# A new pace table, and six query slots instead of four, for the row maxima of a two-layer attention kernel

### What is the reference?

```python
# x is [1, 2048, 256]; two layers of the same outline
x = x + L0_attention(xn) * silu(L0_ffn(xn))
xn = layernorm(x)
# layer 1 attention: 16 heads of 16, causal, with ALiBi
scores = q @ k.T / sqrt(16) + slope[head] * (key - 2047)
scores = where(causal, scores, lowest)
s = (softmax(scores) @ v) @ Wo + bo      # softmax subtracts the row maximum
# layer 1 ffn: 64 experts, the top 8 for each token, capacity 128 rows
probs = softmax(xn @ router); topw, topi = top_k(probs, 8)
ye[e] = (silu(xe[e] @ gate[e]) * (xe[e] @ up[e])) @ down[e]   # xe: tokens sent to expert e
f[token] = sum over k of topw[token, k] * ye[its row k]
x = x + s * silu(f)
```

### Which lines change?

The number of query slots `NQ` rises from 4 to 6, with two more query loads at the start; each slot is reloaded for the chunk six further on. The schedule of the maxima becomes a table. Until unit 20 it is as before. From there it was 4 maxima per unit up to unit 140; now it is 5 per unit in units 21 to 84 (320 maxima) and 160 maxima in units 85 to 121, about 4.3 per unit, after which there are none. The buffer `gate` is no longer its own tile but a view of the experts' weight buffer `wg`, whose experts are done before `gate` is written.

```diff
--- before.py
+++ after.py
@@ -1075,7 +1075,7 @@
         sb = lambda n, s, d=F32: ctx.enter_context(nc.sbuf_tensor("s_" + n, s, d))
         ps = lambda n, s, d=F32: ctx.enter_context(nc.psum_tensor("s_" + n, s, d))
         sem = lambda n: ctx.enter_context(nc.semaphore("s1_" + n))
-        NQ, NE, EP = 4, 3, 2
+        NQ, NE, EP = 6, 3, 2
         ks = [sb(f"ks{i}", [P, 4, N], BF16) for i in range(2)]
         qs = [sb(f"qs{i}", [P, 4, CH], BF16) for i in range(NQ)]
         PT = sb("PT1", [P, 2, 4, CH])
@@ -1092,7 +1092,7 @@
         th, hid = sb("the", [I, EP, P]), sb("hide", [I, EP, P])
         res = sb("res", [P, 2, EP, D])
         wo, bo = sb("wo1", [P, KT, D]), sb("bo", [P, D])
-        gate = sb("gate1", [P, 2, 2, D])
+        gate = wg[:].rearrange("p u e k i -> p (u e k i)")[:, 0:4 * D].rearrange("p (a t c) -> p a t c", a=2, t=2)
         cT = rows[:, 0:2].rearrange("p u e c -> p u (e c)")
         att = res
         got = mem.xT[:].rearrange("p k (b c) -> p k b c", c=D)
@@ -1117,15 +1117,17 @@
         END = [max(n for n, m in enumerate(MAXES) if m[0] == j) for j in range(len(CHUNKS))]
         BEHIND = 4
         AHEAD = END[1] + 1
-        FAST = FIRST[3] - 3
+        PACE = [(0, FIRST[3] - 3, AHEAD, END[3] + 1), (FIRST[3] - 3, FIRST[8] + 5, END[3] + 1, END[11] + 1),
+                (FIRST[8] + 5, FIRST[12] + 2, END[11] + 1, len(MAXES))]
         PAIRS = E // EP
         AT_E, AT_F = 34, 104
 
         def maxes_by(u):
 
-            if u < FAST:
-                return AHEAD + (END[3] + 1 - AHEAD) * (u + 1) // FAST
-            return min(len(MAXES), END[3] + 1 + 4 * (u + 1 - FAST))
+            for u0, u1, n0, n1 in PACE:
+                if u < u1:
+                    return n0 + (n1 - n0) * (u + 1 - u0) // (u1 - u0)
+            return len(MAXES)
 
         def maxes_at(u):
 
@@ -1221,6 +1223,8 @@
             load_keys(0, CH, N, s["k_in0"])
             load_queries(2)
             load_queries(3)
+            load_queries(4)
+            load_queries(5)
             load_keys(1, 0, N, s["k_in1"])
             load_places(1, s["k_in1"])
             sp.dma_start(wo[:], io["Wo1"].rearrange("(k p) n -> p k n", p=P)).then_inc(s["wo_in"], 16)
```

### What did one profiled run look like?

The page is one execution under the profiler, slowest core; times in us unless marked ns, Lnnn a source line. Parts: engine busy times, 40 slices in busy tenths (PEclk is TensorE's granted clock), DMA queues, the critical chain, the costliest instruction groups (busy, mean ns, idle before and its releaser), DMA issues. The chain is left out here.

```text
span 2519.3 us, 47338 instructions
## 1 busy us (share of the span) xinstructions
PE 2189.7 (87%) x18084; PEld 1410.7 (56%) x18084; DVE 1842.1 (73%) x3823; ACT 1249.7 (50%) x2483; POOL 1195.2 (47%) x1146
## 2 busy tenths in 40 slices
PE   3799999999999999999998999966688999997777
PEld 2467767777777777777775555533223555542332
DVE  7578777787777877778877777749686555567883
ACT  2355655556555565555654444432044555454345
POOL 2476766767667676676765000043775000015661
PEclk8899999999999999999999999987599999999899
DMA  5000000000000000000000000011712744632331
GB/s 207 18 11 6 8 10 7 10 6 7 10 7 10 6 7 10 7 10 6 7 3 0 1 0 0 0 43 75 184 52 56 159 114 127 152 89 78 92 94 38
DMA packets 105846, 109.07 MB, mean 43 GB/s; under 512 B 48387, under 2 KB 95031, under 8 KB 104491
## 3 DMA queue, kind: packets, MB, share of 16 engines
q1 hardware_dynamic: 93482, 82.88, 12.1%
q0 software_dynamic: 12288, 25.21, 3.5%
HBM read 74.26 MB, written 42.14 MB: 46 GB/s over the span
## 5 line engine op out<-in xcount | busy, mean ns | idle before, releaser
L1492 DVE TENSOR_REDUCE s_pmax<-s_MX 128x1 f32<-128x512 f32 (+3 forms) x640 | 365.2, 606 | 181.5 <-PE s_MX L1273 87.1
L504 PE MATMUL O<-PT,v_part 128*128 128x128 f16 x6528 | 425.5, 220 | 42.5 <-DVE PT L602 40.2
L1422 ACT ACTIVATE s_PT<-s_ST 128x1024 f32<-128x1024 f32 (+3 forms) x320 | 278.8, 895 | 359.5 <-PE s_ST L1295 198.7
L678 ACT CAST PT<-T 128x512 f16<-128x512 f32 (+3 forms) x640 | 308.7, 524 | 294.3 <-PE T L496 289.0
L602 DVE TENSOR_TENSOR PT<-T,PT 128x512 f16<-128x512 f32 (+3 forms) x640 | 365.4, 604 | 116.5 <-ACT PT L678 112.1
L504 PEld LDWEIGHTS O<-PT,v_part 128*128 128x128 f16 x6528 | 381.0, 98 | 84.8 <-DVE PT L602 72.0
L459 PE MATMUL S<-k_part,qT 128*128 128x512 f16 (+3 forms) x1932 | 402.9, 349 | 6.5 <-POOLq L381 6.5
L645 ACT ACTIVATE probs<-S,negmax 128x1024 f32<-128x1024 f32 (+7 forms) x386 | 334.0, 870 | 113.1 <-DVE negmax L573 100.8
L496 PE MATMUL T<-ident,probs 128*128 128x128 f32 x2176 | 307.2, 275 | 25.8 <-ACT probs L645 22.2
L1169 POOL DMA_INDIRECT xT<-ye,take x128 | 130.6, 1020 | 404.8 <-DMA ye<-s_res 322.6
L1273 PE MATMUL s_MX<-s_ks,s_qs 102*128 102x512 bf16 (+3 forms) x640 | 227.9, 376 | 97.7 <-DVE s_pmax L1492 75.8
(11 more groups left out here) (210 smaller groups left out, 3588.2 us busy)
## 6 DMA issues: line engine op xcount, KB each, us to landing
xe<-zeros SPq DMA_DIRECT2D x8, 1024.0 KB, 19.2
s_rows<-xe SPq DMA_DIRECT2D x32, 256.0 KB, 3.1
ye<-s_res SPq DMA_DIRECT2D x32, 256.0 KB, 2.2
s_qs<-qd SPq DMA_DIRECT2D x96, 64.0 KB
s_wg<-in_gate SPq DMA_DIRECT2D x32, 192.0 KB, 3.3
s_wu<-in_up SPq DMA_DIRECT2D x32, 192.0 KB, 3.8
s_wd<-in_down SPq DMA_DIRECT2D x32, 192.0 KB, 4.0
s_ks<-kd SPq DMA_DIRECT2D x18, 256.0 KB, 8.8
```

What stands on the lines that cost most here:

```text
L504: ins = pe.matmul(O[:, 0:P], mem.v[x][:, b, :], PT[y][:, (g_at + g) % 4, P * (b - b0):P * (b - b0 + 1)], start=(b == 0 and n == 0), stop=( ...
L678: act.copy(PT[0][:, (g_at + g) % 4, 0:w], T[(g_at + g) % 2][:, 0:w]).then_inc(s["pt_high"], 1)
L1422: act.activation(PT[:, u % 2, 2 * pr:2 * pr + 2, q0:CH], ST[pr][:, :, q0:CH], ACT.Exp).then_inc(s["exp_done"], 1)
L1492: ins = v.tensor_reduce(pmax[:, j % 2, hd, tt, r:r + 1], MX[n % 2][:, 0:w], AX.X, ALU.max)
```

### How long did it take before?

| what | value |
|---|---|
| median of 3 runs | 2522.25 us (2520.82 to 2522.57) |
| profiled execution | 2521.45 us, span 2519.3 us |
| PE busy over the span | 2189.7 us (87%) |
| DVE busy over the span | 1842.1 us (73%) |
| ACT, POOL busy | 1249.7 us (50%), 1195.2 us (47%) |
| row maxima on DVE, L1492 | 640, 606 ns each, 365.2 us |
| their matmul on PE, L1273 | 640, 376 ns each, 227.9 us |
| gather of one row on POOL, L1169 | 128, 1020 ns each, 130.6 us |
| adding one gathered row on DVE, L1547, between 2250 and 2440 us | 483 ns each |

### Did it help?

New time over old: 1.0056, so slower.

The changed kernel takes 2536.9 us (median of 6 runs, 2535.41 to 2537.82) against 2522.41 us for the kernel before (6 runs, 2520.24 to 2525.11): 14.5 us slower, a ratio of 1.0056 with a 95% interval of 1.0043 to 1.0069.

A forecast was written before the change was run, and what follows sets the result against it. DVE and the gathers were taken to limit the late units, PE the experts' units; 22 us late gain less 18 us early cost left 4 us, called 6 with some work in PE's gaps: 2516 us, range 2502 to 2530.

The forecast's parts named there:

- The cost beside the experts, 14 us at 0.25 us each: Experts' units: some 55 more maxima on busy PE, each 0.25 us with mask and weight load, cost 14 us.
- That DVE has room there: Beside the experts: DVE, busy for 183.24 us of 318 us, has room for the added maxima.
- The strongest way to the other side: Experts' stage: fifth maximum waits on two banks, 0.45 us; gathers allow 20 us only; 2533 us. Slower by over 0.2%: 0.22.
- Thirteen maxima ahead of the experts, at 4 us: Units 21 to 33: 13 more maxima at nearly 0.7 us, 9 us; PE's 5.62 us wait leaves 4 us.
- The late gain, 26 us less 4: Late units: freed maxima give 26 us as gathers allow, less 4 us for fuller units 104 to 121: 22 us.
- The balance: Whole of layer 1: late gain 22 us against early cost 18 us leaves 4 us; called 6 us faster.

### Why was the prediction wrong?

The forecast was 2516 us, 6 us faster, in a range of 2502 to 2530 us. The kernel took 2536.9 us against 2522.41 us. The reason is that the maxima moved beside the experts cost more than twice what was reckoned: the experts' stage, from the first to the last hidden layer, grew from 302.7 to 335.4 us. By the schedule 55 more maxima fall in it, so each costs 0.59 us. Half of that is PE's own work, and the other half is PE waiting until DVE has emptied a bank. (For one maximum PE writes a block of scores into one of two PSUM banks and DVE reduces it.)

**The cost beside the experts, 14 us at 0.25 us each: this step failed.** It priced a maximum by PE's work alone, from the step of one matmul to the next. That part was nearly right: PE's busy time in the stage grew by 16.1 us, 0.29 us each. What was left out is that a maximum holds one of two banks until DVE has reduced it, some 0.6 us, while PE fills one in 0.22 us. A fifth maximum per unit makes runs of three with only 0.45 us of other matmuls inside, and PE's waits for DVE there rose from 7.5 to 29.4 us. Of these, 23.8 us stand at the third maximum of a run that begins while DVE is still busy with the experts' hidden layer, and only 1.5 us at the third of the runs in the units between. PE's other waits in the stage shrank, so its idle time grew by 16.6 us. That DVE's reductions cause it was shown by changing only them: with the reductions of that stage over every second column (380 instead of 606 ns in the changed kernel), the stage took 286.8 us with the old schedule and 306.2 with the new one. PE's extra work stayed at 16.1 us and its extra idle time fell from 16.6 to 3.3 us. No run gave the maxima a third bank or put the fifth one elsewhere in the unit, so whether that would save the wait is not shown.

The Trainium skill, "Perfetto Trace Analysis", section "Matmuls", says that independent matmul groups should rotate through different PSUM banks, so that an engine empties one while the next is filled. The trace agrees, and shows that a rotation through two banks hides the reduction only while DVE keeps up: the wait of 0.66 us came at the third maximum in a row, with DVE late from the hidden layer.

**That DVE has room there.** DVE was busy for 177.45 of 302.7 us in this stage before and for 206.72 of 335.4 us after, so there was room on average. It was no answer, because the wait arises within one microsecond and not over the stage.

**The strongest way to the other side** was named rightly in kind, the fifth maximum waiting on the two banks, and taken as too cheap: 0.45 us each and 2533 us, where 0.59 us each and 2536.9 us were measured. Its own terms (4 us ahead of the experts, 55 maxima at 0.45 us, a late gain of 20 us) add up to 2531 us, and with the 4 us taken off the late gain to 2535 us, so the range, which ended at 2530 us, left out the case that it had named.

**Thirteen maxima ahead of the experts, at 4 us.** They cost nothing: the first hidden layer came at 1945.4 us, 1946.5 before. PE had waited 5.62 us there for the first experts' rows, and with the moved maxima in front it came to them without a wait:

```profile
1937.40 0.66 PE L1327 MATMUL s_TR<-ident,s_rows 128*128 128x128 f32 x4
```

With these thirteen moved alone, the stretch from the start of layer 1's stream to the first hidden layer took 133.5 us against 133.8. That kernel took 2512.74 us against 2523.64, but the gain is not theirs: most of it lies beside the experts, where the same number of maxima per unit fell at other places and the stage took 295.0 us instead of 302.7.

**The late gain, 26 us less 4.** From the last hidden layer to the end, 270.1 us became 253.7, a gain of 16.4 us where 22 were forecast. The mechanism was right and the size was off. POOL's waits for DVE, the room that the gathers leave, fell from 38.1 to 19.8 us, about the half foreseen. The forecast had taken 26 us although its own reckoning of that room gave some 20; with 20 it would have said 16. Behind the last maximum DVE waited for gathers, which come every 1.3 us. With every second gather left out in both kernels, the same stretch took 263.8 us with the old schedule and 217.1 with the new one, so the gathers hold back 30 of a possible 46.7 us.

**The balance.** -1.1 + 32.7 - 16.4 gives 15.2 us, the difference of the two spans. The three terms were forecast as 4, 14 and 22 us, so the experts' stage came out 18.7 us dearer and the late gain 5.6 us smaller, and the 5.1 us that the thirteen maxima did not cost were luck on the other side. (76 maxima left the late units, where the forecast had about 72.) The six query slots, their loads and the shared buffer had no part in it that can be measured: with the old schedule they took 2524.43 us against 2523.64.

### What carries over to other kernels?

Work put into another engine's gaps is priced by what it holds as well as by what it takes: if PE fills a buffer in 0.22 us and another engine needs 0.6 us to empty it, a third filler in a row costs PE a wait wherever that engine is just then behind, however idle it is on average. Here such runs cost 23.8 us behind the hidden layers and 1.5 us elsewhere. Before work is moved out of a crowded stage, look at what the stage waits for next; here the gathers, at 1.3 us each, left only 16.4 us of 46.7. A cheap place for moved work is in front of a wait that is there anyway, as the 5.62 us before the first experts were.

### What did the runs show of the hardware?

- The time of a maximum-reduction on DVE out of a PSUM bank follows the number of columns read, and reading every second one costs nothing extra. The maxima in the experts' stage of the changed kernel, grouped by width:

```profile
L1496 DVE TENSOR_REDUCE s_pmax<-s_MX 128x1 f32<-128x512 f32 x211 | 138.6, 687 | 82.8 <-PE s_MX L1277 62.7 <-PE s_MX L1280 13.7 <-DVE s_hide L1538 6.1
L1496 DVE TENSOR_REDUCE s_pmax<-s_MX 128x1 f32<-128x256 f32 x30 | 12.6, 419 | 9.6 <-PE s_MX L1280 8.8 <-PE s_MX L1277 0.5
L1496 DVE TENSOR_REDUCE s_pmax<-s_MX 128x1 f32<-128x128 f32 x30 | 8.5, 284 | 5.6 <-PE s_MX L1280 4.8 <-DVE s_hide L1538 0.7
```

  With every second of 512 columns it took 421 ns, against 419 ns for 256 adjacent ones. From 687 and 284 ns a step of 128 columns is worth about 134 ns, and an estimated 150 ns do not depend on the columns. So half the columns take 0.61 of the time and not 0.5.
- A fuller PE went with a higher granted clock behind the last maximum: PE was busy for 63.72 of 95.0 us at a mean granted clock of 0.82 of 2.4 GHz, a mix of its two levels, and with half of the gathers left out for 54.78 of 61.0 us at 0.97. The busy share does not settle it alone: in the stage just before, PE was busy for 56.60 of 82.0 us, much the same share, at 0.94.
- Where within a unit the same number of maxima falls changed the experts' stage from 302.7 to 295.0 us. This was not looked for, and was seen in one profile; the four runs of that kernel (2510.02 to 2514.74 us) all lie below all thirteen of the kernel before (2519.02 us and more).
